# Normalisations of an adaLN transformer block cut into six pieces, that of batch 3 moved into an output product, epsilon folded into the logarithm, and the batch loop unrolled

## What was changed

A normalisation has six pieces in place of four: 0 mean, differences and squares; 1 variance and inverse root; 2 and 3 scaling and high part of one half of the features each; 4 and 5 the low part of one half each. Epsilon is no longer added by VectorE on the way out of PSUM: ScalarE reads PSUM and adds it as the bias of the logarithm. The same holds for the root mean square of the feed-forward. On ScalarE piece 1 now stands ahead of the copies of the turned probabilities. The first normalisation of batch 1 takes steps 1 to 6, that of batch 2 steps 7 and 11 to 15, and that of batch 3 leaves quads 2 and 3 for the output product of batch 1. A second normalisation takes five steps instead of four. The loop over batches 1 and 2 is unrolled for all engines; the inner loop of the output product stays. The first piece of ternary weights is loaded in step 17 instead of step 10, since its buffer now holds batch 2's differences.

```diff
+        FIRST_STEPS = {1: [(1, 0)], 2: [(1, 1)], 3: [(1, 2)], 4: [(1, 3)], 5: [(1, 4)], 6: [(1, 5)], 7: [(2, 0)], 11: [(2, 1)], 12: [(2, 2)], 13: [(2, 3)], 14: [(2, 4)], 15: [(2, 5)]}
+        SECOND_STEPS = {0: [0], 1: [1], 2: [2], 3: [3, 4], 4: [5]}
+        def norm_pieces(g, j):
+            pieces = [(first_norm(b), piece) for b, piece in FIRST_STEPS.get(g * J + j, [])]
+            if g > QUADS:
+                b = (g - 1) // QUADS - 1
+                pieces += [(second_norm(b), piece) for piece in SECOND_STEPS.get((g - 1) % QUADS * J + j, [])]
+            return pieces
...
-            for q in range(3):
-                quad(q, 0, q * J, q * J - J, Uses(LN_USES + (q > 0) * (FIRST_USES + (q - 1) * (QUAD_USES + LN_USES)), int(q > 0)),
-                     norms=pieces(first_norm(q + 1), first_norm(q) if q else None), first=q == 0)
...
-                with eng.Fori(1, B - 1) as b:
-                    batch(b, b * BATCH_USES + (SECOND_BASE - BATCH_USES), bank, 1, 0)
...
+            for g in range(B * QUADS + 1):
...
+                quad(g, b, lead * J, lag * J, uses, first=g == 0, drain=g == B * QUADS, after=after, ffn=spread)
+                if lead == 0 and g > 0:
+                    out_product(b - 1, uses)
...
         # gpsimd
             def out_product(b, uses):
+                if b == 1:
+                    for step in range(2):
+                        norm_step(step, first_norm(3), uses)
                 if not last(b):
                     rotate(b * H + (H + J), False)
...
         # scalar
-            def inverse_root(x, log_done, done, count):
-                nc.scalar.activation(x, x, ACT.Ln).then_inc(log_done, 1)
-                act.wait_ge(log_done, count + 1)
+            def inverse_root(x, eps, sources, done, uses, scale=1.0):
+                half = S // sources
+                for part in range(sources):
+                    u, bank = uses.next()
+                    act.wait_ge(t_full, u + 1)
+                    act.wait_ge(t_free, u)
+                    nc.scalar.activation(x[:, part * half:(part + 1) * half], bank[:, 0:half], ACT.Ln,
+                                         bias=eps[:, 0:1], scale=scale).then_inc(t_free, 1)
+                act.wait_ge(t_free, u + 1)
                 nc.scalar.activation(x, x, ACT.Exp, scale=-0.5).then_inc(done, 1)
...
-                    norm_use = uses.next() if norms[j] and norms[j][1] < 2 else None
+                    for norm, piece in norm_pieces(g, j):
+                        if piece == 1:
+                            norm_step(piece, norm, uses)
+                        if piece == 0:
+                            squares = uses.next()
                     for use in range(2 if normalise else 0):
                         turned_high(n, j, use, uses)
...
-                    if norms[j]:
-                        apply_norm(norms[j][1], norms[j][0], norm_use)
+                    for norm, piece in norm_pieces(g, j):
+                        if piece == 0:
+                            square_differences(norm, *squares)
+                        if piece in (2, 3):
+                            norm_step(piece, norm, uses)
...
             def out_product(b, uses):
+                if b == 1:
+                    for step in range(4):
+                        norm_step(step, first_norm(3), uses)
...
         # vector
                 if step == 1:
-                    u, bank = uses.next()
-                    dve.wait_ge(t_full, u + 1)
-                    nc.vector.tensor_scalar(norm.rs, bank[:, :], LN_EPS, None, ALU.add).then_inc(t_free, 1)
-                if step == 2:
+                    uses.next()
+                if step in (2, 3):
+                    c = step - 2
...
+                if step in (4, 5):
+                    c = step - 4
...
-            def take_mean_square(uses):
...
+                if b == 1:
+                    for step in range(6):
+                        norm_step(step, first_norm(3), uses)
                 for m in range(DC):
                     dve.wait_ge(wo_psum, b * DC + (m + 1))
...
         # tensor
                 for m in range(DC):
                     out_heads(m, range(J))
+                    if b == 1:
+                        norm_step(m, first_norm(3), uses)
                     with pe.Fori(1, QUADS - 1) as q:
                         out_heads(m, [q * J + j for j in range(J)])
```

More of the change, by code:

```diff
@@ L237, in __init__ @@
                 self.d, self.sq, self.sum, self.rs = slots[:, 0:2], slots[:, 2:4], slots[:, 4], slots[:, 5]
-                self.direct = isinstance(L, int) and L in (0, 2 * B - 1)
+                self.direct = self.L in (0, 2 * B - 1)
+        NORM_ORDER = [(SA, 0), (SA, 1), (SA, 2), (SB, 0), (SA, 3), (SB, 1), (SB, 2), (SB, 3)]
         def first_norm(b):
[L242 to L245, removed]
+            norm = Norm(b, x_in[:, :, :], h_split[:, :, :, b * S:(b + 1) * S], SA, CA)
+            if b == 2:
+                norm.d, norm.sq = x_in[:, :, :], slots_a[:, 4:6]
+                norm.sum, norm.rs = slots_b[:, 4], slots_b[:, 5]
+            if b == 3:
+                norm.d, norm.sq = x_in[:, :, :], h2_split[:, :, :, :].rearrange("p t c n -> p (t c n)").bitcast(F32)\
+                    .rearrange("p (c n) -> p c n", c=DC)
+                norm.sum, norm.rs = ffn_sq, spare
@@ new lines, in schedule @@
+        def schedule(eng, quad, out_product, norm_step, ffn, uses):
+            for g in range(B * QUADS + 1):
+                lead = g % QUADS
+                b, lag = g // QUADS, (lead - 1) % QUADS
+                after = b - 1 if lead == 1 and b > 0 else None
+                part = (g - 6) % QUADS
+                spread = (part, (g - 6) // QUADS) if g >= 6 and part < 3 else None
+                quad(g, b, lead * J, lag * J, uses, first=g == 0, drain=g == B * QUADS, after=after, ffn=spread)
+                if lead == 0 and g > 0:
+                    out_product(b - 1, uses)
+            for step in range(6):
+                norm_step(step, second_norm(B - 1), uses)
+            ffn(B - 1, uses)
@@ L381, in load_x @@
             def load_x(b):
-                if b > 0:
+                if b == B - 1:
+                    sp.wait_ge(f_squared, FC)
+                    sp.wait_ge(f_lo, FC)
+                elif b > 0:
                     sp.wait_ge(ln_squared, DC * b)
@@ L416, in load_residual @@
             def load_residual(b):
-                if not (isinstance(b, int) and b == 0):
+                if b > 0:
                     sp.wait_ge(x_mid_done, b * DC)
@@ L437, in norm_step, with quad @@
                 pass
-            def quad(g, b, h_lead, h_lag, uses, norms=(None,) * J, first=False, drain=False, ffn=None):
+            def quad(g, b, h_lead, h_lag, uses, first=False, drain=False, after=None, ffn=None):
                 for j in range(J):
@@ L446, in quad @@
                         swap_halves(n, 1, k_swap, first and j == 0)
+                    if (g, j) == (QUADS, 1):
+                        sp.wait_ge(ln_lo, DC * 3)
+                        load_ternary(0)
                     if isinstance(g, int) and (g, j) in ((2, 0), (2, 1), (3, 2), (4, 0)):
                         load_wo(((2, 0), (2, 1), (3, 2), (4, 0)).index((g, j)))
-                    if norms[0] and norms[0][0].shift == SB and j == 0:
+                    if after is not None and j == 0:
                         load_residual(b)
+                    if (g, j) == (2 * QUADS, 1):
+                        load_x(B - 1)
             def before_step(g, j):
-                if j == 2 and g < 2:
-                    load_x(g + 2)
+                if j == 2 and g == 0:
+                    load_x(2)
                 if j == 3 and g < 2:
                     load_w(g + 2)
[L458 to L461, removed]
                 if j == 3 and g == 2:
@@ L536, in quad @@
                     split = runs(first, drain, j)[1]
-                    if norms[j]:
-                        norm_step(norms[j][1], norms[j][0], uses)
-                    if split and not turned_in_out_product(norms, j):
+                    for norm, piece in norm_pieces(g, j):
+                        norm_step(piece, norm, uses)
+                    if split and not (after is not None and j == 0):
                         rotate(n, first and j == 1)
@@ L590, in inverse_root @@
                 nc.scalar.activation(x, x, ACT.Exp, scale=-0.5).then_inc(done, 1)
             def norm_step(step, norm, uses):
[L593 to L597, removed]
                 if step == 0:
-                    for c in range(DC):
-                        nc.scalar.activation(norm.sq[:, c], norm.d[:, c], ACT.Square).then_inc(ln_squared, 1)
+                    square_differences(norm, *uses.next())
@@ L601, in apply_norm @@
                 if step == 1:
-                    inverse_root(norm.rs, ln_log, ln_rstd, norm.L)
-                if step == 2:
[L604 to L607, removed]
```

(51 more changed lines are left out.)

93 lines of the change are left out of this document (42 added, 51 removed).

## What the kernel has to compute

```python
sa, ca, ga, sb, cb, gb = modulation(silu(c) @ wmod)
ga, gb = sign(g) * max(|g|, 0.25) for each
h = layernorm(x) * (1 + ca) + sa                  # first normalisation, eps 1e-5
q, k, v = h @ Wq.T + bq, h @ Wk.T + bk, h @ Wv.T + bv
q, k = rope(q), rope(k)
context = softmax(causal(q @ k.T / sqrt(128))) @ v
x = x + ga * (context @ Wo.T + bo)                # output product
h = layernorm(x) * (1 + cb) + sb                  # second normalisation
a = square(relu(h @ ternary(W_fc).T))
x = x + gb * ((a * rsqrt(mean(a * a) + eps)) @ ternary(W_proj).T)
```

## The kernel as it stood

| | |
|---|---|
| median of 3 runs | 804.9 us (804.52 to 805.59) |
| the profiled execution | 802.16 us, span 800.4 us |
| TensorE matmuls busy | 737.8 us (92%) |
| VectorE busy | 623.4 us (78%) |
| ScalarE busy | 592.9 us (74%) |
| GpSimd busy | 575.5 us (72%) |
| granted TensorE clock, mean | 0.978 |
| chain that ended last | TensorE 72%, VectorE 13%, ScalarE 5%, issue 5% |

### One profiled run, no edit

One profiled execution on the slowest core, in us unless ns is written; L12 is line 12 of the kernel. 1 busy time (PEld: TensorE's weight loads), 2 busy tenths in 40 slices (PEclk: granted clock), 3 DMA queues, 4 the chain that ended last, 5 costly groups with the idle time before them and its releaser, 6 DMA issues.

```text
span 800.4 us, 15890 instructions
## 1 busy us (share of the span) xinstructions
PE 737.8 (92%) x4808; PEld 454.9 (57%) x4808; DVE 623.4 (78%) x1180; ACT 592.9 (74%) x1352; POOL 575.5 (72%) x456
## 2 busy tenths in 40 slices
PE   6879989999979999999999898999999899989865
PEld 4345555666536666666646565666646566656422
DVE  3689999999788989897718988897718989886345
ACT  3478888999747889798708888797708889785336
POOL 0698889889677778888727878888737879881204
PEclk8799999999999999999999999999999999999979
DMA  8343444243203222222203222222203222120000
GB/s 308 88 132 80 132 116 123 54 100 87 79 1 80 54 53 61 47 55 54 53 28 80 56 64 47 51 54 54 53 27 80 54 66 56 46 48 1 27 0 27
DMA packets 31877, 53.52 MB, mean 67 GB/s; under 512 B 5296, under 2 KB 8368, under 8 KB 31792
## 3 DMA queue, kind: packets, MB, share of 16 engines
q1 hardware_dynamic: 31792, 52.48, 25.3%
HBM read 16.81 MB, written 2.10 MB: 24 GB/s over the span
## 4 chain that ended last, share of the span: by engine, by line
PE 72%; DVE 13%; ACT 5%; issue 5%; POOL 2%; DMA 2%; DVEq 0%; POOLq 0%; ACTq 0%; SPq 0%
PE t_bank L1084 15%; PE q_bank L1084 13%; PE k_bank L1084 13%; PE ctx_bank L1084 11%; PE s_bank L1084 9%; PE t_bank L1145 6%; DVE pT_split L856 3%; ACT s_bank L647 2%; DMA x_in<-in_xT 2%; DVE h_split L828 1%; DVE prob L848 1%; DVE turned L836 1%; DVE arena L822 1%; PE s_bank L1132 1%; PE t_bank L1110 1%
## 5 line engine op out<-in xcount | busy, mean ns | idle before, releaser
L531 POOL TENSOR_TENSOR rotated<-rotated,turned 128x512 f32<-128x512 f32 x128 | 179.0, 1399 | 10.0
L528 POOL TENSOR_TENSOR rotated<-swapped,cos_sin 128x512 f32<-128x512 f32 x128 | 165.3, 1291 | 8.3 <-DMA swapped<-biased 7.9
L627 ACT ACTIVATE pT_split<-t_bank 128x512 f16<-128x512 f32 (+1 forms) x192 | 94.6, 523 | 58.1 <-PE t_bank L1145 57.9
L647 ACT ACTIVATE s_bank<-s_bank,neg_max 128x512 f32<-128x512 f32 (+3 forms) x256 | 129.0, 507 | 3.7 <-DVE neg_max L863 3.7
L1084 PE MATMUL s_bank<-k_split,q_split 128*128 128x512 f16 (+3 forms) x768 | 126.9, 301 | 0.0
L856 DVE SCALAR_TENSOR_TENSOR pT_split<-t_bank,pT_split 128x512 f16<-128x512 f32 (+1 forms) x192 | 109.0, 594 | 22.3 <-ACT pT_split L627 21.1
L548 POOL TENSOR_TENSOR k_split<-rotated,k_split 128x512 f16<-128x512 f32 x64 | 75.0, 1172 | 67.9 <-ACT k_split L641 67.9
L1084 PE MATMUL ctx_bank<-pT_split,v_split 128*128 128x512 f16 (+3 forms) x768 | 114.8, 299 | 0.0
L1145 PE MATMUL t_bank<-ident,prob 128*128 128x128 f32 x640 | 94.3, 275 | 21.8 <-DVE pT_split L856 10.3
L863 DVE TENSOR_REDUCE neg_max<-s_bank 128x1 f32<-128x512 f32 (+3 forms) x256 | 112.2, 480 | 0.0
L1084 PE MATMUL q_bank<-h_split,w_split 128*128 (+1 forms) x384 | 96.3, 388 | 9.5 <-issue 7.4
(11 more groups left out here) (139 smaller groups left out, 1249.9 us busy)
## 6 DMA issues: line engine op xcount, KB each, us to landing
swapped<-biased SPq DMA_DIRECT2D x256, 128.0 KB, 2.3
residual<-in_wqkvT SPq DMA_DIRECT2D x9, 512.0 KB, 6.8
x_in<-in_xT SPq DMA_DIRECT2D x4, 512.0 KB, 4.5
scratch<-in_woT SPq DMA_DIRECT2D x4, 512.0 KB, 3.7
residual<-in_xT SPq DMA_DIRECT2D x4, 512.0 KB, 4.9
out_T<-residual SPq DMA_DIRECT2D x8, 256.0 KB, 2.0
arena<-in_wqkvT SPq DMA_DIRECT2D x3, 512.0 KB, 7.9
prob<-in_wmod SPq DMA_DIRECT2D x1, 1024.0 KB, 10.7
```

The lines of the kernel that those rows point to most:

```text
L528: nc.gpsimd.tensor_tensor(rotated[:, i], swapped[:, i], cos_sin[:, 1], ALU.mult).then_inc(rope_sin, 1)
L531: nc.gpsimd.tensor_tensor(rotated[:, i], rotated[:, i], turned[:, i], ALU.add).then_inc(rope_done, 1)
L627: nc.scalar.activation(pT_split[:, (j + 1) % 2, 0, t_cols(use)], bank[:, 0:t_width(use)], ACT.Copy, scale=P_SCALE).then_inc(pT_hi, 1)
L647: nc.scalar.activation(s_flat[:, o:o + w], s_flat[:, o:o + w], ACT.Exp, bias=neg_max[:, j % 2, qt:qt + 1], accum_out=row_sum[:, j % 2, qt: ...
```

## Forecast, written ahead of the run

TensorE was taken to set the pace except where a normalisation runs (VectorE fuller there). Net 3 us from moved first normalisations, 3 from second ones, 2 back edge, 1.3 end: about 9 us, so 796 us, range 790 to 804.

## Timing with the edit

The kernel now needs 1.6% less time.

| | before | after |
|---|---|---|
| median | 804.96 us (804.52 to 805.59, 4 runs) | 791.94 us (791.38 to 794.88, 4 runs) |
| profiled execution | 802.16 us, span 800.4 | 791.38 us, span 789.6 |

The ratio is 0.984, 95% interval 0.9812 to 0.9868: the kernel became 13.0 us faster. A second timing of the same kernel on another chip gave 792.62 against 804.76 us, ratio 0.9855 (0.9816 to 0.9894).

The account below looks back on a forecast made before the run.

Parts of the forecast that it names:

- likeliest case: Whole kernel: 796 us, about 9 us faster; faster by over 0.2% was given a chance of 0.84.
- The early stretch: 59 to 145 us, batch 3's normalisation leaves: 7 us back; behind 145 us, four pieces of batch 2 lose 2 us.
- The output product: Second output product, TensorE full: batch 3's products lengthen it by 2.05 us, the rest of that normalisation hides.
- Second normalisations: Three inside the stream: product pair split over two steps and epsilon gone, 1 us each, 3 us.
- The back edge of the batch loop: Loop's back edge, 2.23 us of issue, goes with the unrolling: 2 us saved.
- The end: Last chain: 0.69 us epsilon and a like addition before the last root go, 1.3 us saved.
- The strongest way to the other side: ScalarE logarithm and exponential ahead of probability copies, some 1.5 us lost per normalisation, longer code's fetches: 808 us; slower 0.09.

## Looking back

### Why the prediction was right, and which of its terms were off

The forecast was 796 us, 9 us faster, in a range of 790 to 804. Measured were 791.9 us, 13.0 us faster; between the two profiled executions 10.8 us. The direction and the mechanisms held, and the time lay in the range, below its likeliest case. The terms of the sum add up to 9.3 us: the traces gave 1.5 us more, and the other 2.2 us lie outside the two traces. Steps are counted one head each from the start of the pipeline, and a stretch runs from the values product of its first step to that of its last.

**Main cause.** VectorE work of the normalisations was taken out of steps in which VectorE was the fuller engine and TensorE waited for it. That brought 6.8 of the 10.8 us between the two profiled executions, in two parts of like size. The first is the placement of the first normalisations. That of batch 3 left the early steps, where weights are split and VectorE was busy 76.6 of 81.0 us, for the second output product, where VectorE was nearly idle. With the first normalisations of batches 1 to 3 put back and all else of the change kept, steps 4 to 19 took 140.6 us, as before (140.4), against 135.5, 135.8 and 134.8 in three profiles with the change. That is 5.2 us, of which about 4.2 are batch 3's, with its buffers and loads, and 1.0 (0.6 to 1.6) the spreading of batches 1 and 2; the output product took 1.7 back. Net 3.5 us. The second part, 3.7 us, is the second normalisations, whose two scaling products went to separate steps and whose epsilon left VectorE; putting back the one or the other lengthened them (below). Apart from VectorE's work, unrolling the batch loop brought 2.9 us, and the last chain about 1.

**The early stretch: 7 us back where weights are split (steps 4 to 12), 2 lost behind it (12 to 19), 5 in all.** Measured 5.9 and 1.1, 4.9 in all. Each of the two was 0.9 to 1.1 us too large, and as they have opposite signs the errors cancelled: that the sum came out is luck. That epsilon on ScalarE might have brought this gain was tested and is false: without the new placement it left the stretch unchanged (140.6 us), and with the placement kept and epsilon back on VectorE the stretch took 135.75 us.

**The output product: 2.05 us longer,** by four matmuls for batch 3's mean and variance. Measured 1.71. The term was sized by the row of the mean and variance products, 12.3 us over 24, times four; what such matmuls add between their neighbours is 0.43 us each, 1.71 for the four, though each is recorded as 0.59 us long. The rest of that normalisation hid, as forecast: VectorE finished it about 2 us before the last head's product, although the copy into the residual had to wait behind it.

**Second normalisations: 1 us each, by the split pair and the epsilon.** Measured 1.25, 1.34 and 1.09. The size was nearly right. The shares were measured afterwards, by putting one of the two back at a time. With the two scaling products in one step again, and all else of the change kept, the stretches were 3.2, 0.75 and 0.14 us longer, and in the first of these some 1.7 us are a fall of TensorE's clock. With epsilon back on VectorE and the logarithm behind ScalarE's copies they were 0.73, 1.05 and 0.78 us longer. The two do not simply add up: in the second normalisation 0.75 and 1.05 stand beside 1.34 for both.

**The back edge of the batch loop: 2 us.** Measured 2.40 us at the step behind it, and 2.9 from step 4 to 63 with the smaller savings and losses; unrolling alone took the kernel from 804.3 to 801.4 us (interval of the ratio 0.9933 to 0.9988). The profile of the kernel before had shown the price as 2.23 us in which TensorE waited for nothing that the profile shows.

**The end, by the two epsilon additions that all engines wait for there: 1.3 us.** In the last normalisation the kernel before has an addition of 0.69 us and a logarithm of 0.63 after it; after, one logarithm from PSUM of 0.69:

```profile
769.31 0.69 DVE L817 TENSOR_SCALAR arena<-t_bank 128x512 f32<-128x512 f32 x1 [3.48 <-PE t_bank L1104]
770.03 0.63 ACT L588 ACTIVATE arena<-arena 128x512 f32<-128x512 f32 x1 [3.02 <-DVE arena L817]
```
```profile
759.01 0.69 ACT L582 ACTIVATE arena<-t_bank,ln_eps 128x512 f32<-128x512 f32 x1 [1.62 <-PE t_bank L1100]
```

At the last root 0.86 us of additions and 0.63 of logarithm became 1.04. With the gaps between them that is 0.7 and 0.5 us, 1.2 in all, close to the term. The length of the whole end is less clear: from step 64 it took 74.27 us before and 73.11 and 73.96 in two profiles of the kernel after. In the second of these, four matmuls of the last normalisation ran in part at the lower clock and took 3.12 us against 1.95.

**The strongest way to the other side: ScalarE's logarithm ahead of the copies costs 1.5 us per normalisation and the longer code is slow to fetch, 808 us.** Neither came. The second step of the second and third second normalisations, where the logarithm stands ahead of the copies, took 8.48 us, against 9.28 with the logarithm behind them and epsilon on VectorE (in the first it was 9.57 against 9.27, and the step behind it 9.51 against 10.54). With the loop unrolled and nothing else changed no step became longer by more than 0.1 us but the first output product, by 0.62.

**What the sum lacked.** The granted clock. Between the two profiles it cost 1.68 us at the drain, and in a second profile of the kernel after 1.7 us in another place. The start was 1.55 us shorter, but that is not shown to be the clock's: the start took 62.1 to 65.4 us in eight profiles of this and the nearby kernels, and the shortest of them ran its first 62 us at a mean clock of 0.89, where the kernel after had 0.97. The profile that the sum was built on was also a quick one: it took 802.16 us where the median was 804.96, while the kernel after was profiled at 791.38, near its median of 791.94. So 2.2 of the 13.0 us lie outside the two traces. Fewer pauses would mean fewer falls of the clock; but executions without a profile leave no rows, so it is not shown that the 2.2 us went there.

### What to carry to other kernels

Read a stage's slack before moving work into it. The same normalisation, with its loads, cost 4.2 us where VectorE was 95% busy, and 1.7 us, its bare matmuls, in a stage where VectorE and ScalarE stood idle. To size such a move, cut both traces at one repeated product and compare step by step: identical steps agreed to 0.01 us, while whole executions of the kernel before, taken with the experiments, scattered from 801.6 to 810.0 us. Effects of 0.2 us that no timing could have told apart were plain in steps that otherwise repeat exactly; in the early steps, three profiles of the same placement differed by 1.0 us, and there one profile does not settle so small an effect. A loop over large bodies can pay for its back edge in full: here, one back edge in a stage where all engines were nearly full cost 2.4 us.

### What the runs showed of the hardware

**A short pause can cost more than itself, and does not always.** TensorE's granted clock fell to its lower level, 1.2 GHz, after pauses of 1.65, 1.70, 1.72 and 2.77 us. In other executions it stayed at 2.4 GHz after the same pause of 2.77 us; over eight profiles of this and the nearby kernels it fell in four and stayed in four. After two pauses of the kernel before, of 1.80 and 2.23 us, it stayed as well:

```profile
444.17 0.44 PE L1145 MATMUL t_bank<-ident,prob 128*128 128x128 f32 x2 [1.80 <-DVE pT_split L856]
...
496.32 1.03 PE L1084 MATMUL q_bank<-h_split,w_split 128*128 x4 [2.23 <-issue]
```

A fall cost 1.7 us: that much at the drain, where the pause was the same, and 1.7 of the 2.5 us at 448 us in the second profile of the kernel after, where the pause itself was 0.87 us longer. On this the Trainium skill, "TensorE: Matmul & The Clock Gate", in "What's actually happening", says that the point of transition depends on where the first matmul lands, and calls the number of slow matmuls at a kernel's start run-variable. The drain agrees in so far as the clock of one kernel fell behind the same pause in its first profile and not in its second.

**VectorE's product of two SBUF tensors can take twice as long beside GpSimd.** The scaling product (128x512 float32, both inputs in SBUF) took 0.74 to 0.75 us where GpSimd stood idle, in the first and the last normalisation, and 1.5 and 1.6 us as a pair beside GpSimd's rotations. From the timeline before, one of the pairs in the stream beside the GpSimd work, then the last:

```profile
438.87 1.28 POOL L531 TENSOR_TENSOR rotated<-rotated,turned 128x512 f32<-128x512 f32 x1
439.16 3.10 DVE L822 SCALAR_TENSOR_TENSOR arena<-arena,mod 128x512 f32<-128x512 f32 x2
...
440.10 1.61 POOL L548 TENSOR_TENSOR q_split<-rotated,q_split 128x512 f16<-128x512 f32 x1
```
```profile
771.36 1.42 DVE L822 SCALAR_TENSOR_TENSOR arena<-arena,mod 128x512 f32<-128x512 f32 x2 [1.36 <-ACT arena L590]
```

In the third second normalisation the two products, one a step, took 0.79 and 1.00 us after the change, also beside GpSimd, so their sum fell from 3.1 to 1.8 us with no work removed. In the second one the two profiles of the kernel after differ: the second product took 0.74 us in the first profile, and in the second profile 1.74 us, beside two GpSimd instructions:

```profile
441.29 0.74 DVE L825 SCALAR_TENSOR_TENSOR arena<-arena,mod 128x512 f32<-128x512 f32 x1
```
```profile
442.18 1.28 POOL L517 TENSOR_TENSOR rotated<-rotated,turned 128x512 f32<-128x512 f32 x1
442.26 1.74 DVE L825 SCALAR_TENSOR_TENSOR arena<-arena,mod 128x512 f32<-128x512 f32 x1
443.41 1.60 POOL L534 TENSOR_TENSOR q_split<-rotated,q_split 128x512 f16<-128x512 f32 x1
```

The copy that TensorE waits for comes later in VectorE's stream, TensorE's pause there was 1.70 us in place of 0.83, and it was behind this pause that the clock fell. The subtraction that reads one input from PSUM kept its 0.68 to 0.69 us everywhere. The Trainium skill, "GPSIMD Engine Reference", "1. Specifications", lists GpSimd's SBUF interfaces as shared with VectorE, with contention for VectorE instructions that have two SBUF inputs; the trace agrees, with 0.74 us against 1.5 and more, though overlap alone does not always cost: the product of 0.74 us at 441 us lay beside GpSimd work too. A mean of such a group, 1291 ns here, is the price of no single place.
